# One loop body in another order on all four engines, with transposes and a mask product split over two halves of TensorE's rows

## The chip, the cores and the metric

The kernel runs on one core of one Trainium2 chip. The metric is the device time of one execution in microseconds (us). TensorE is the matmul engine (PE in the profile, its weight loads PEld), VectorE is DVE, ScalarE is ACT, GpSimd is POOL, and SyncE (SP) issues transfers.

## The reference

Two parts run one after the other on a hidden state of 4 batches x 1024 tokens x 128 channels, all in float32. The first is a recurrent memory layer. The change doesn't touch it. The second is a transformer of six layers; nearly all of the time is there:

```python
def attn_layer(x, Wqkv, qs, ksc, Wo):
    q, k, v = jnp.split(x @ Wqkv, 3, -1)          # 16 heads of 64
    q = l2norm(q) * qs
    k = l2norm(k) * ksc
    q = q * cos * scale + rotate_half(q) * sin * scale
    k = k * cos * inv + rotate_half(k) * sin * inv
    out = local_attention(q, k, v)                # windows of 32, own and previous one
    return out @ Wo

def ffn_layer(x, g, bln, W1, b1, W2, b2):
    xn = (x - mu) / jnp.sqrt(var + 1e-05) * g + bln
    a, gate = jnp.split(xn @ W1 + b1, 2, -1)
    return a * jax.nn.gelu(gate, approximate=False) @ W2 + b2
```

Both layers add their input again. A token attends to its own window of 32 tokens and the one before it.

## The kernel before

`stream` computes the transformer. A tile is one window of 32 tokens of all four batches, so 128 tokens; 32 windows x 6 layers make 192 tiles. Each engine has one `body(n)`, which `drive` writes out six times, then runs in a loop of two bodies, then writes out six times more. The work of a tile is spread over several bodies (a software pipeline): body n projects tile n, transposes queries and keys of tile n-1, and works on the attention of tiles n-1 to n-3 and the feed-forward part of tiles n-3 to n-5. Nothing else orders the work: each engine runs its body as it is written, and semaphores (`wait(engine, name, tile, loop)`) hold an instruction until the named step of that tile is done.

One body has these steps on TensorE (names of the tiles as in the profile):
- three projections (`project`, L491, R<-wqkv,xt): 128 tokens x 1024 columns each, for queries, keys and values;
- four sets of transposes (`transposes`, L497, R<-ident,...): rotated_q, rotated_k, probs and attn_out, each eight blocks of 128x128 float32 through a product with the identity;
- the mask (L567, R<-maskb,identb): two bfloat16 products of 128x512 that put the attention mask into the accumulator; then the scores (L574, R<-keys_t,queries_t) and probabilities times values (L587, R<-values_ring,probs_t), 64 small products each, which use a block of 64 rows and 32 columns of the array;
- Wo (L538), the centring product (L592), the variance (L609), and the three products of the feed-forward part: gate (L551), hidden (L600) and down (L519).

ACT squares queries and keys (q_squares, k_squares), copies the transposed tiles and the values out of the accumulators (queries_t, keys_t, probs_t, values_raw, attn_out_t), and takes logarithm and exponential for every normalisation, the exponential of the scores and the GELU. DVE sums (q_sums, k_sums), scales (normed_q, normed_k), takes row maxima and sums of the softmax, and adds the residuals (MS after attention, XS at the end of a layer). POOL copies the tile's input (xt) and rotates queries and keys in six passes of 128x1024: for each of q and k a product with the sine table (normed to rotated), one with the cosine table (in place in normed), and a sum. SP moves the values to a ring in SBUF with eight transfers a tile, and loads the next layer's weights.

The accumulators are R0, R2, R4 (1024 columns, two banks each) and b6, b7 (one bank each). Before, R4 takes queries, then transposed probs, then the attention output; R2 takes keys, values and transposed attn_out; R0 takes transposed q, transposed k and the scores.

Of the kernel before, what the change touches and what calls it, by code (L numbers as in the profile page):

```python
# [21 lines left out]
P = 128  # L22
# [5 lines left out]
def transformer(nc, x_mid, Wqkv, q_scale, k_scale, Wo, ln_g, ln_b, W1, b1, W2, b2,  # L28
# [7 lines left out]
    B = 4  # L36
# [10 lines left out]
    with ExitStack() as ctx:  # L47
# [22 lines left out]
        identb = sb("identb", [P, P], BF16)  # L70
# [27 lines left out]
def prep(nc, e):  # L98


    (XS, MS, w1, b1c, b2c, qks, ident, ones, identb, maskb, R0, R2, b6) = (e[k] for k in (
        "XS", "MS", "w1", "b1c", "b2c", "qks", "ident", "ones", "identb", "maskb", "R0", "R2", "b6"))
# [4 lines left out]
    with ExitStack() as ctx:  # L107
# [57 lines left out]
        def _(dve):  # L165
            dve.memset(XS[64:128, :, 0:1], 0.0)
            dve.memset(MS[64:128, :, 0:1], 0.0)
            for g in range(GROUPS):
# [4 lines left out]
            dve.tensor_copy(identb[:, :], ident[:, :])  # L173
            dve.tensor_copy(maskb[:, :].rearrange("p (m c k) -> p m c k", m=3, c=PAIRS),
                            maskf[:, :, :].unsqueeze(2).to_broadcast([P, 3, PAIRS, 2 * WIN]))
            for l in range(LAYERS):
                dve.wait_ge(b1_mm, l + 1)
                dve.tensor_scalar(w1[:, l, :], w1[:, l, :], lng[:, l:l + 1], None, ALU.mult).then_inc(w1_scaled, 1)
# [201 lines left out]
def stream(nc, e):  # L380


    (XS, MS, tab, wqkv, wo, w1, w1_now, w2, b1c, b2c, qks, ident, center, ones, identb, maskb, R0, R2, R4, b6, b7) = (e[k] for k in (
        "XS", "MS", "tab", "wqkv", "wo", "w1", "w1_now", "w2", "b1c", "b2c", "qks", "ident", "center", "ones", "identb", "maskb",
# [8 lines left out]
    with ExitStack() as ctx:  # L393
        def sb(name, shape, dt=F32):
# [38 lines left out]
        names = ("buffers_cleared keys_cleared w1_in x_copied x_ready queries_made keys_made values_made "  # L433
# [4 lines left out]
                 "values_in_sbuf values_by_key attn_issued attn_made attn_normed attn_transposed attn_in_sbuf attn_projected "  # L438
# [8 lines left out]
        flat = lambda t: t.rearrange("p c k -> p (c k)")  # L447
        tokens = lambda t: t.rearrange("p (b i) -> p b i", i=WIN)

# [35 lines left out]
        def _(pe):  # L485
# [9 lines left out]
            def transposes(region, src, sig):  # L495
                for p in range(PAIRS):
                    mm = pe.transpose(region[:, p * P:(p + 1) * P], src[:, p * P:(p + 1) * P], ident[:, :])  # L497
                mm.then_inc(s[sig], 1)

            def body(n, par, l=None):  # L500
                if here(n, l):
                    pe.wait_ge(wqkv_in, loaded(n))
                    wait(pe, "x_copied", n, l)
                    wait(pe, "attn_normed", n - 3, l)
                    if not here(n - 3, l):
                        wait(pe, "q_normed", n - 1, l)
                    project(n, par, 0, R4, "queries_made")
                if here(n - 3, l):
                    wait(pe, "attn_normed", n - 3, l)
                    if here(n - 1, l):  # L510
                        wait(pe, "values_in_sbuf", n - 1, l)
                    else:
                        wait(pe, "attn_in_sbuf", n - 4, l)
                    transposes(R2, attn_out, "attn_transposed")
                if here(n - 5, l):
# [5 lines left out]
                    mm.then_inc(s["ffn_projected"], 1)  # L521
                if here(n - 1, l):
                    wait(pe, "q_rotated", n - 1, l)
                    wait(pe, "variance_logged", n - 4, l)
                    if not here(n - 4, l):
                        wait(pe, "maxima_subtracted", n - 2, l)
                    transposes(R0, rotated_q, "q_transposed")
                if here(n, l):
                    wait(pe, "attn_in_sbuf", n - 3, l)
                    if not here(n - 3, l):  # L530
                        wait(pe, "values_in_sbuf", n - 1, l)
                    project(n, par, 1, R2, "keys_made")
                if here(n - 3, l):
                    pe.wait_ge(wo_in, loaded(n - 3))
                    wait(pe, "attn_in_sbuf", n - 3, l)
                    wait(pe, "mid_normed", n - 4, l)
# [1122 lines left out]
```

## Time and profile before

| | |
|---|---|
| time, median of 3 runs | 3624.46 us (3623.54 to 3626.12) |
| the profiled execution's own time | 3625.06 us |
| its span, first to last instruction | 3623.2 us |
| TensorE busy | 3346.1 us (92%) |
| POOL busy | 2968.6 us (82%) |
| DVE, ACT busy | 2664.5, 2633.0 us |
| mean granted clock of TensorE | 0.948 of 2.4 GHz |

The span is 1.86 us shorter than the time of the same execution. "Busy" counts the time in which an engine has at least one instruction in work; a matmul that waits in TensorE's pipeline behind others is busy too, so a busy TensorE says that it was never without work, not that it worked at its peak. Start times of consecutive groups tell how long a group holds the engine, and that is what is added up below.

### The profile page before, as it was taken

Reading aid. Unit: us, or ns where it says so; the run is one execution under the profiler, and the core shown is the slowest. Engines: PE = TensorE matmul, PEld = TensorE weight load, DVE = VectorE, ACT = ScalarE, POOL = GpSimd, SP = SyncE. Lnnn points to the kernel's source line nnn. Section 1 sums busy time; section 2 is a strip of 40 time slices with the busy share of each in tenths; the row PEclk is TensorE's granted clock in tenths of the full one; section 3 lists DMA queues with packets and bytes.
Section 4 is the critical chain, followed back from the end, with each engine's and each line's share of the span. In section 5 each row is a group of like instructions: output and inputs, shape, how many; then the busy total and the mean of one; then the engine's idle time right before and its main releaser. Section 6 shows DMA issues by size and latency. Waiting matters only on the chain. (4 is left out here: it accounts for less than half of the span.)

```text
span 3623.2 us, 163560 instructions
## 1 busy us (share of the span) xinstructions
PE 3346.1 (92%) x68276; PEld 2607.2 (72%) x68276; DVE 2664.5 (74%) x4444; ACT 2633.0 (73%) x4161; POOL 2968.6 (82%) x1763
## 2 busy tenths in 40 slices
PE   3760789999999999999999999999999999999994
PEld 1550467777777777777777777777777777777773
DVE  6565567777777777777777777777777777777775
ACT  3432367777777787777777787777777787777774
POOL 0321679999999999999999999999999999999991
PEclk8565899999999999999999999999999999999996
DMA  0004011111211111211111211111111111111111
GB/s 26 2 4 156 24 41 31 35 29 35 64 35 30 33 33 31 70 29 35 29 35 36 63 33 31 35 29 46 53 35 30 33 33 49 35 29 35 29 35 53
DMA packets 95860, 138.46 MB, mean 38 GB/s; under 512 B 31808, under 2 KB 40000, under 8 KB 94528
## 3 DMA queue, kind: packets, MB, share of 16 engines
q1 hardware_dynamic: 90096, 132.26, 14.4%
q10 hardware_dynamic: 5712, 5.49, 0.4%
q8 instruction: 34, 0.56, 0.1%
q14 instruction: 18, 0.15, 0.0%
HBM read 30.82 MB, written 4.19 MB: 10 GB/s over the span
## 5 line engine op out<-in xcount | busy, mean ns | idle before, releaser
L491 PE MATMUL R<-wqkv,xt 128*128 (+1 forms) x2304 | 1091.7, 597 | 13.0 <-POOL xt L781 6.6
L491 PEld LDWEIGHTS R<-wqkv,xt 128*128 128x128 f32 x2304 | 395.8, 192 | 296.8 <-issue 282.4
L795 POOL TENSOR_TENSOR rotated_k<-normed_k,scaled_tables 128x1024 f32<-128x1024 f32 x192 | 455.3, 2371 | 183.9 <-DVE normed_k L710 183.9
L792 POOL TENSOR_TENSOR rotated_q<-normed_q,scaled_tables 128x1024 f32<-128x1024 f32 x192 | 454.7, 2368 | 52.4 <-POOL scaled_tables L785 18.9
L799 POOL TENSOR_TENSOR rotated_q<-rotated_q,normed_q 128x1024 f32<-128x1024 f32 x192 | 453.5, 2362 | 15.1
L803 POOL TENSOR_TENSOR rotated_k<-rotated_k,normed_k 128x1024 f32<-128x1024 f32 x192 | 452.3, 2356 | 15.1
L801 POOL TENSOR_TENSOR normed_k<-normed_k,scaled_tables 128x1024 f32<-128x1024 f32 x192 | 454.7, 2368 | 0.0
L797 POOL TENSOR_TENSOR normed_q<-normed_q,scaled_tables 128x1024 f32<-128x1024 f32 x192 | 454.3, 2366 | 0.0
L538 PEld LDWEIGHTS b<-attn_out_t,wo 128*128 128x128 f32 x3072 | 372.9, 192 | 91.0 <-issue 91.0
L681 ACT ACTIVATE attn_out_t<-R 128x1024 f32<-128x1024 f32 x192 | 197.7, 1030 | 291.1 <-PE R L497 291.1
L538 PE MATMUL b<-attn_out_t,wo 128*128 128x128 f32 x3072 | 374.0, 275 | 0.4 <-issue 0.4
L642 ACT ACTIVATE keys_t<-R 128x1024 f32<-128x1024 f32 x192 | 197.0, 1026 | 197.4 <-PE R L497 197.4
L728 DVE TENSOR_REDUCE row_max<-R 128x16 f32<-128x1024 f32 x192 | 235.1, 1225 | 134.4 <-PE R L574 134.4
L710 DVE TENSOR_TENSOR normed_q<-R,q_rnorm 128x1024 f32<-128x1024 f32 x192 | 235.2, 1225 | 119.8 <-ACT q_rnorm L623 119.8
L574 PEld LDWEIGHTS R<-keys_t,queries_t 64*32 64x32 f32 x24576 | 254.2, 105 | 83.7 <-issue 83.7
L763 DVE SCALAR_TENSOR_TENSOR XS<-b,b2c,MS 64x128 f32 (+1 forms) x192 | 65.9, 343 | 320.5 <-PE b L519 318.1
L587 PE MATMUL R<-values_ring,probs_t 64*32 64x64 f32 x24576 | 285.5, 226 | 16.3 <-issue 15.1
L574 PE MATMUL R<-keys_t,queries_t 64*32 64x64 f32 x24576 | 285.6, 226 | 1.6 <-issue 1.5
L743 DVE TENSOR_REDUCE prob_sum<-probs 128x16 f32<-128x1024 f32 x192 | 234.2, 1220 | 64.8 <-ACT probs L665 64.8
L587 PEld LDWEIGHTS R<-values_ring,probs_t 64*32 64x32 f32 x24576 | 258.5, 105 | 24.3 <-issue 17.8
L702 DVE TENSOR_REDUCE q_sums<-q_squares 128x16 f32<-128x1024 f32 x192 | 234.2, 1220 | 42.1 <-ACT q_squares L629 39.4
L710 DVE TENSOR_TENSOR normed_k<-R,k_rnorm 128x1024 f32<-128x1024 f32 x192 | 235.1, 1225 | 35.9 <-ACT k_rnorm L623 26.0
(271 smaller groups left out, 7445.3 us busy)
## 6 DMA issues: line engine op xcount, KB each, us to landing
values_ring<-values_raw SPq DMA_DIRECT2D x1536, 64.0 KB, 2.0
wqkv<-in_Wqkv SPq DMA_DIRECT2D x6, 1536.0 KB, 6.4
wo<-in_Wo SPq DMA_DIRECT2D x6, 512.0 KB, 4.0
keys_t<-in_zeros SPq DMA_DIRECT2D x5, 512.0 KB, 3.5
w<-in_W ACTq DMA_DIRECT2D x1, 2304.0 KB, 13.3
Y<-in_hidden SPq DMA_DIRECT2D x1, 2048.0 KB, 7.3
memory_res<-in_hidden SPq DMA_DIRECT2D x8, 256.0 KB, 2.9
x_mid<-Y SPq DMA_DIRECT2D x8, 256.0 KB, 2.0
```

The costliest lines, as they stand in the source:

```text
L491: mm = pe.matmul(region[:, 512 * h:512 * h + 512], x_tile[:, par, :], wf[:, bass.ds(o, 512)], start=True, stop=True)
L538: mm = pe.matmul(b6[:, 0:P], wo[:, p * DIM:(p + 1) * DIM], attn_out_t[:, p, :], start=(p == 0), stop=(p == PAIRS - 1))
L574: mm = pe.matmul(R0[t, a * HS + p * K2:a * HS + (p + 1) * K2], queries_t[q, p, t], keys_t[q, :, p, t], start=False, stop=True, skip_group_ ...
L587: mm = pe.matmul(R4[t, o:o + DH], probs_t[q, p, t], values_ring[q, b, p * DH:(p + 1) * DH], start=True, stop=True)
L710: dve.tensor_tensor(heads(dst[:, :]), heads(region[:, :]), rnorm[:, :].unsqueeze(2).to_broadcast([P, HEADS, DH]), ALU.mult).then_inc(s[sig ...
L728: dve.tensor_reduce(row_max[:, :, :], sv, AX.X, ALU.max).then_inc(s["row_maxima"], 1)
L792: pool.tensor_tensor(Q4(rotated_q[:, :]), swapped(normed_q[:, :]), table(1), ALU.mult).then_inc(s["q_sin"], 1)
L795: pool.tensor_tensor(Q4(rotated_k[:, :]), swapped(normed_k[:, :]), table(3), ALU.mult).then_inc(s["k_sin"], 1)
L797: pool.tensor_tensor(Q4(normed_q[:, :]), Q4(normed_q[:, :]), table(0), ALU.mult).then_inc(s["q_cos"], 1)
L799: pool.tensor_tensor(rotated_q[:, :], rotated_q[:, :], normed_q[:, :], ALU.add).then_inc(s["q_rotated"], 1)
L801: pool.tensor_tensor(Q4(normed_k[:, :]), Q4(normed_k[:, :]), table(2), ALU.mult).then_inc(s["k_cos"], 1)
L803: pool.tensor_tensor(rotated_k[:, :], rotated_k[:, :], normed_k[:, :], ALU.add).then_inc(s["k_rotated"], 1)
```

## The change

The arithmetic stays the same; three things differ.

1. Each 128x128 transpose becomes two of 64 rows (`t = slice(64 * r, 64 * r + 64)`): the upper and the lower half of the array's rows, each with a 64x64 identity, write 64 columns into different banks. ACT's copies read the two banks through `halves` and `banks` instead of `flat`. A `sem_inc` on TensorE stands ahead of each set. The mask product is split in the same way: `spreadb` (64 rows used for each of the two) takes the place of `identb`.
2. The order of all four bodies: keys are projected first (into R4), then values (R2), then queries (R0); hidden and down products of tile n-5 stand between them; Wo, gate, variance and centring each run later in the pipeline; the attention output is transposed in the same body that made it, near its end. The feed-forward part ends one body later (tile n-5 instead of n-4).
3. POOL does the sine products of tile n in body n itself, at its end, and the cosine products and sums of tile n-1 at its start. A small copy of the mask (`mask_now`), set by two transfers a layer, replaces a computed mask position.

The diff in its core (the ACT, DVE and POOL bodies are only reordered, with the accumulators named anew; the rows under it show POOL's):

```diff
-        identb = sb("identb", [P, P], BF16)
+        spreadb = sb("spreadb", [P, P], BF16)
+        mask_now = sb("mask_now", [P, PAIRS * 2 * WIN], BF16)
         maskb = sb("maskb", [P, 3 * PAIRS * 2 * WIN], BF16)
...
-            dve.tensor_copy(identb[:, :], ident[:, :])
+            for q in (slice(0, WIN), slice(64, 64 + WIN)):
+                dve.tensor_copy(spreadb[q, :].rearrange("p (b i) -> p b i", b=B), ident[q, q].unsqueeze(1).to_broadcast([WIN, B, WIN]))
+            for q in (slice(WIN, 64), slice(64 + WIN, P)):
+                dve.memset(spreadb[q, :], 0.0)
...
-        flat = lambda t: t.rearrange("p c k -> p (c k)")
+        halves = lambda t: t.rearrange("p c (r k) -> p r c k", r=2)
+        banks = lambda t: t.rearrange("p (r c k) -> p r c k", r=2, c=PAIRS)
...
             def transposes(region, src, sig):
+                pe.sem_inc(s["transposes_issued"], 1)
                 for p in range(PAIRS):
-                    mm = pe.transpose(region[:, p * P:(p + 1) * P], src[:, p * P:(p + 1) * P], ident[:, :])
+                    for r in range(2):
+                        t = slice(64 * r, 64 * r + 64)
+                        o = 512 * r + 64 * p
+                        mm = pe.transpose(region[:, o:o + 64], src[t, p * P:(p + 1) * P], ident[t, t])
...
+            def free(l, *users):
+                for name, t in users:
+                    if here(t, l):
+                        wait(pe, name, t, l)
+                        return
...
+                    free(l, ("attn_normed", n - 3), ("k_in_sbuf", n - 2), ("k_normed", n - 1))
+                    project(n, par, 1, R4, "keys_made")
+                if here(n - 5, l):
+                    wait(pe, "gelu_made", n - 5, l)
+                    free(l, ("mid_added", n - 4), ("variance_logged", n - 5))
+                    for c in range(HC):
+                        mm = pe.matmul(b7[:, c * P:(c + 1) * P], w1_now[:, c * P:(c + 1) * P], normed_mid[:, :],
+                                       start=True, stop=True)
+                    mm.then_inc(s["hidden_made"], 1)
+                if here(n, l):
+                    free(l, ("attn_in_sbuf", n - 3), ("q_in_sbuf", n - 2), ("values_in_sbuf", n - 1))
+                    project(n, par, 2, R2, "values_made")
...
+                if here(n, l):
+                    free(l, ("maxima_subtracted", n - 2), ("q_normed", n - 1))
+                    project(n, par, 0, R0, "queries_made")
+                if here(n - 4, l):
+                    wait(pe, "mid_squared", n - 4, l)
+                    if l or n - 5 >= 0:
+                        pe.wait_ge(s["x_ready"], n - 5 + NW + 1)
+                    pe.matmul(b7[:, 0:P], ones[:, :], centred_squares[:, :], start=True, stop=True).then_inc(s["variance_made"], 1)
+                if here(n - 2, l):
+                    wait(pe, "exps_made", n - 2, l)
+                    free(l, ("values_in_sbuf", n), ("attn_in_sbuf", n - 3), ("q_in_sbuf", n - 2))
+                    transposes(R2, probs[:, :, :, :].rearrange("p c a k -> p (c a k)"), "probs_transposed")
+                    wait(pe, "k_rotated", n - 1, l)
+                    free(l, ("k_normed", n), ("attn_normed", n - 3), ("k_in_sbuf", n - 2))
+                    transposes(R4, rotated_k, "k_transposed")
...
+                    wait(pe, "q_rotated", n - 1, l)
+                    free(l, ("probs_in_sbuf", n - 2), ("values_in_sbuf", n), ("attn_in_sbuf", n - 3))
+                    transposes(R2, rotated_q, "q_transposed")
...
+                    wait(pe, "k_in_sbuf", n - 1, l)
+                    wait(pe, "q_in_sbuf", n - 1, l)
+                    free(l, ("q_normed", n), ("maxima_subtracted", n - 2))
+                    if par == 1:
+                        pe.wait_ge(s["keys_cleared"], loaded(n - 1))
+                        pe.wait_ge(s["mask_in"], layer(n - 1) * 32 + (window(n - 1) + (NW - 1)) // NW * 16 + 16)
+                    mask = mask_now[:, :] if par == 1 else maskb[:, 2 * HS:3 * HS]
+                    pe.sem_inc(s["mask_issued"], 1)
+                    for a in range(2):
+                        q = slice(64 * a, 64 * a + 64)
+                        pe.matmul(R0[:, a * HS:(a + 1) * HS], spreadb[q, :], mask[q, :], start=True, stop=False, skip_group_check=True)
+                    for p in range(PAIRS):
...
+                    wait(pe, "attn_normed", n - 2, l)
+                    free(l, ("q_in_sbuf", n - 1))
+                    transposes(R2, attn_out, "attn_transposed")
...
+                    free(l, ("gelu_made", n - 4))
...
+                    act.activation(halves(keys_t[:, 1 - par, :, :]), banks(R4[:, :]), ACT.Copy).then_inc(s["k_in_sbuf"], 1)
...
+                sp.wait_ge(s["scores_made"], t0 + 1)
+                sp.dma_start(mask_now[:, :], maskb[:, HS:2 * HS]).then_inc(s["mask_in"], 16)
```

TensorE, before: body 5 (the last one that is written out ahead of the loop), from the projection of the queries of tile 5 on (R4<-wqkv) to the centring product. R0, R2, R4, b6 and b7 are the accumulators.

```order
L491 MATMUL R4<-wqkv,xt 128x512 x2
L497 MATMUL R2<-ident,attn_out 128x128 x8
L519 MATMUL b7<-activated,w2 128x128 x3
L497 MATMUL R0<-ident,rotated_q 128x128 x8
L491 MATMUL R2<-wqkv,xt 128x512 x2
L538 MATMUL b6<-attn_out_t,wo 128x128 x8
L497 MATMUL R0<-ident,rotated_k 128x128 x8
L551 MATMUL b7<-normed_mid,w1_now 128x128 x3
L497 MATMUL R4<-ident,probs 128x128 x8
L567 MATMUL R0<-maskb,identb 128x512 x2
L574 MATMUL R0<-keys_t,queries_t 32x64 x64
L587 MATMUL R4<-values_ring,probs_t 32x64 x64
```

TensorE, of the change: the same body, from the projection of its queries (R0<-wqkv) to the centring product.

```order
L498 MATMUL R0<-wqkv,xt 128x512 x2
L551 MATMUL b7<-centred_squares,ones 128x128
L510 MATMUL R2<-ident,probs 128x64 x16
L510 MATMUL R4<-ident,rotated_k 128x64 x16
L565 MATMUL b7<-attn_out_t,wo 128x128 x8
L572 MATMUL b6<-normed_mid,w1_now 128x128 x3
L510 MATMUL R2<-ident,rotated_q 128x64 x16
L590 MATMUL R4<-values_ring,probs_t 32x64 x64
L606 MATMUL R0<-mask_now,spreadb 128x512 x2
L612 MATMUL R0<-keys_t,queries_t 32x64 x64
L510 MATMUL R2<-ident,attn_out 128x64 x16
L622 MATMUL b6<-MS,center 128x128
```

The products with probabilities (L590) now stand ahead of the scores, the mask between the two, and each set of transposes has 16 products of 64 columns. Between a full-array product and one on part of the rows or columns there are eight changes of shape in a body now (before probs, before Wo, before rotated_q, before L590, before the mask, before the scores, before attn_out, before centring); before there were two (before L574, after L587).

POOL, before: one body.

```order
L781 COPY xt<-XS 128x128
L785 TENSOR_TENSOR scaled_tables<-qks,tab 128x256
L792 TENSOR_TENSOR rotated_q<-normed_q,scaled_tables 128x1024
L795 TENSOR_TENSOR rotated_k<-normed_k,scaled_tables 128x1024
L797 TENSOR_TENSOR normed_q<-normed_q,scaled_tables 128x1024
L799 TENSOR_TENSOR rotated_q<-rotated_q,normed_q 128x1024
L801 TENSOR_TENSOR normed_k<-normed_k,scaled_tables 128x1024
L803 TENSOR_TENSOR rotated_k<-rotated_k,normed_k 128x1024
```

POOL, of the change: one body.

```order
L798 COPY xt<-XS 128x128
L801 TENSOR_TENSOR normed_k<-normed_k,scaled_tables 128x1024
L803 TENSOR_TENSOR rotated_k<-rotated_k,normed_k 128x1024
L805 TENSOR_TENSOR normed_q<-normed_q,scaled_tables 128x1024
L807 TENSOR_TENSOR rotated_q<-rotated_q,normed_q 128x1024
L810 TENSOR_TENSOR scaled_tables<-qks,tab 128x256
L817 TENSOR_TENSOR rotated_k<-normed_k,scaled_tables 128x1024
L820 TENSOR_TENSOR rotated_q<-normed_q,scaled_tables 128x1024
```

The same eight instructions: the first five now work on tile n-1, and the two that wait for DVE's normed_k and normed_q of tile n (L817, L820) stand last, where in the old body they stood third and fourth and worked on tile n-1.

## Rows read from the trace of the kernel before

**Rows 1.** The page, part 1: busy time of each engine.

```profile
PE 3346.1 (92%) x68276; PEld 2607.2 (72%) x68276; DVE 2664.5 (74%) x4444; ACT 2633.0 (73%) x4161; POOL 2968.6 (82%) x1763
```

**Rows 2.** Windows: length, PE, PEld, DVE, ACT, POOL busy (count), clock, DMA.

```profile
432.00:3472.00 3040.00, 3027.75 (x63026) 2379.80 (x63028) 2311.59 (x3518) 2392.13 (x3706) 2787.95 (x1485) 1.00 0.15 37
```

**Rows 3.** Timeline of PE, one body: start us, length us, engine, line, tile.

```profile
2001.76 0.83 PE L551 MATMUL b<-normed_mid,w_now 128*128 128x128 f32 x6
2002.43 1.04 PE L497 MATMUL R<-ident,probs 128*128 128x128 f32 x8
2003.30 0.59 PE L567 MATMUL R<-maskb,identb 128*128 128x512 bf16 x2
2003.83 1.48 PE L574 MATMUL R<-keys_t,queries_t 64*32 64x64 f32 x128
2005.21 1.47 PE L587 MATMUL R<-values_ring,probs_t 64*32 64x64 f32 x128
2006.61 0.49 PE L592 MATMUL b<-MS,center 128*128 x2
2006.94 1.88 PE L491 MATMUL R<-wqkv,xt 128*128 x4
2008.66 0.83 PE L600 MATMUL b<-normed_mid,w_now 128*128 128x128 f32 x6
2009.33 0.39 PE L609 MATMUL R<-centred_squares,ones 128*128 128x128 f32 x2
2009.55 1.88 PE L491 MATMUL R<-wqkv,xt 128*128 x4
...
2015.40 1.95 PE L538 MATMUL b<-attn_out_t,wo 128*128 128x128 f32 x16
2017.19 1.04 PE L497 MATMUL R<-ident,rotated_k 128*128 128x128 f32 x8
2018.06 0.83 PE L551 MATMUL b<-normed_mid,w_now 128*128 128x128 f32 x6
```

**Rows 4.** Timeline of POOL, one body, with idle time before in brackets.

```profile
2000.30 0.29 POOL L781 COPY xt<-XS 128x128 f32 x1
...
2001.43 2.37 POOL L792 TENSOR_TENSOR rotated_q<-normed_q,scaled_tables 128x1024 f32<-128x1024 f32 x1
2004.77 2.37 POOL L795 TENSOR_TENSOR rotated_k<-normed_k,scaled_tables 128x1024 f32<-128x1024 f32 x1 [0.96 <-DVE normed_k L710]
2007.09 2.37 POOL L797 TENSOR_TENSOR normed_q<-normed_q,scaled_tables 128x1024 f32<-128x1024 f32 x1
...
2016.60 0.29 POOL L781 COPY xt<-XS 128x128 f32 x1
```

**Rows 5.** Window of line 574 alone: length, PE busy (count), PEld busy (count).

```profile
2003.82:2003.90 0.08, 0.07 (x8) 0.07 (x15) 1.00 1.12 339
```

**Rows 6.** Window of line 141, products with one column: same columns.

```profile
361.80:364.00 2.20, 2.19 (x21) 2.20 (x21) 1.00 0.03 7
```

**Rows 7.** Weight loads: a transpose's (durations ns), Wo's (busy us, mean ns).

```profile
L497 PEld LDWEIGHTS R<-ident,probs x1536: 140/141/144, 421.2 to 3548.1; 128*128 128x128 f32 x192
L538 PEld LDWEIGHTS b<-attn_out_t,wo 128*128 128x128 f32 x3072 | 372.9, 192 | 91.0 <-issue 91.0
```

**Rows 8.** The page, part 5: two DVE groups; busy us, mean ns, idle before.

```profile
L710 DVE TENSOR_TENSOR normed_q<-R,q_rnorm 128x1024 f32<-128x1024 f32 x192 | 235.2, 1225 | 119.8 <-ACT q_rnorm L623 119.8
L702 DVE TENSOR_REDUCE q_sums<-q_squares 128x16 f32<-128x1024 f32 x192 | 234.2, 1220 | 42.1 <-ACT q_squares L629 39.4
```

**Rows 9.** Line 819, eight transfers a tile: length of an issue in ns, landing.

```profile
L819 SPq DMA_DIRECT2D values_ring<-values_raw x1536: 507/590/1843, 397.6 to 3544.8; - x192
...
DMA to landing us min/median/max: 1.9/2.0/3.2
```

**Rows 10.** Lines 781 and 765: durations, first and last start.

```profile
L781 POOL COPY xt<-XS x192: 283/292/310, 380.8 to 3500.2; 128x128 f32 x186, 128x128 f32<-128x128 f32 x6
L765 DVE SCALAR_TENSOR_TENSOR XS<-b,b2c,MS x192: 356/357/358, 469.0 to 3572.8; 64x128 f32 x186, 64x128 f32<-64x128 f32 x6
```

More of the change, by code:

```diff
@@ new lines, in body @@
+                if here(n - 4, l):
+                    wait(act, "variance_made", n - 4, l)
+                    act.activation(log_var[:, :], b7[:, 0:P], ACT.Ln, bias=eps[:, 0:1], scale=1.0 / DIM).then_inc(s["variance_logged"], 1)
+                    wait(act, "variance_logged", n - 4, l)
+                    wait(act, "mid_normed", n - 5, l)
+                    act.activation(rstd[:, :], log_var[:, :], ACT.Exp, scale=-0.5).then_inc(s["rstd_ready"], 1)
+                if here(n, l):
+                    wait(act, "queries_made", n, l)
+                    wait(act, "q_summed", n - 1, l)
+                    act.activation(q_squares[:, :], R0[:, :], ACT.Square).then_inc(s["q_squared"], 1)
@@ new lines, in body @@
+                if here(n - 1, l):
+                    wait(act, "k_transposed", n - 1, l)
+                    wait(act, "scores_made", n - 2, l)
+                    act.activation(halves(keys_t[:, 1 - par, :, :]), banks(R4[:, :]), ACT.Copy).then_inc(s["k_in_sbuf"], 1)
+                if here(n - 2, l):
+                    wait(act, "probs_transposed", n - 2, l)
+                    wait(act, "attn_made", n - 3, l)
+                    act.activation(halves(probs_t[:, :, :]), banks(R2[:, :]), ACT.Copy).then_inc(s["probs_in_sbuf"], 1)
@@ L714, in body @@
                 if here(n, l):
[L715 to L717 removed]
+                    square_sums(n, l, k_squares, "k_squared", k_sums, "k_summed", k_clamped, "k_logged", "k_sums_clamped")
@@ new lines, in body @@
+                if here(n - 5, l):
+                    t = n - 5
+                    w, b2 = window(t), b2c[:, bass.ds(layer(t), 1)]
+                    wait(dve, "ffn_projected", t, l)
+                    if here(t + 1, l):
+                        wait(dve, "x_copied", t + 1, l)
+                    dve.scalar_tensor_tensor(out=lower(XS, w), in0=tokens(b7[0:64, 384:512]), scalar=b2[0:64], in1=lower(MS, w),
+                                             op0=ALU.add, op1=ALU.add)
+                    dve.scalar_tensor_tensor(out=upper(XS, w), in0=tokens(b7[64:128, 384:512]), scalar=b2[64:128], in1=upper(MS, w),
+                                             op0=ALU.add, op1=ALU.add).then_inc(s["x_ready"], 1)
```

269 lines of the change are left out of this document (95 added, 174 removed).

## The prediction

> **What bounds the kernel now.** I read the page first: TensorE is busy for 92% of the span and POOL for 82% [rows 1]. These are averages over stages, so the windows come next. From 432 to 3472 us, 84% of the span, TensorE is busy 99.6% of the time at the full clock, POOL 91.7%, ACT 79%, DVE 76% [rows 2]. That stage is a loop of one body per tile, and its period is the distance of two copies of xt: 2016.60 - 2000.30 = 16.30 us [rows 4].
>
> Is the busy TensorE at its limit or waiting inside its pipeline? For that I read start times. A projection holds it 1.72 us (2008.66 - 2006.94), three products of the feed-forward part 0.67, a set of transposes 0.87, the mask 0.53, scores 1.38, probabilities times values 1.40, centring 0.33, variance 0.22, Wo 1.79 [rows 3]. One body has 3 x 1.72 + 3 x 0.67 + 4 x 0.87 + 0.53 + 1.38 + 1.40 + 0.33 + 0.22 + 1.79 = 16.30 us. The sum of the work is the period; TensorE alone bounds the loop. POOL has one idle stretch, 0.96 us ahead of the sine product of the keys, for DVE's normed_k [rows 4]. Without it POOL would need 16.30 - 0.96 = 15.34 us; that is the next limit, only 6% away.
>
> **The change part by part, TensorE.** In a projection 512 columns of each of the four records hold the array 1.72 / 4 = 0.43 us. A transposed block of 128 columns holds it 0.87 / 8 = 0.109 us, the same rate. A block of 64 columns should take 0.054. The sixteen new products of a set use two halves of the rows in turn. If both halves work at once, a set takes 8 x 0.054 = 0.44 us; one after the other it stays at 0.87. No row shows a split transpose, so this is decided by the nearest row: in the first 0.08 us of the scores 15 weight loads and 8 products begin [rows 5]. A load of 128 columns with a product of one column takes 2.20 / 21 = 0.105 us [rows 6], so 32 columns about 0.026; 15 loads one after the other would take 0.39 us, and 8 products 0.43. So more than four run at once. The array has four blocks of 32 columns, so some of them share columns and differ in their half of the rows. I take 0.44 us: it saves 4 x 0.43 = 1.72 us. The mask goes from two streams of 0.215 to two at once: 0.22, saving 0.21. The Trainium skill (TensorEngine Tiling (Array Packing), Performance Considerations) also promises a factor of two where the contraction is at most 64.
>
> Against it stand the changes of shape: eight instead of two. The mask streams 2 x 0.215 = 0.43 us but holds TensorE for 0.53 before the scores begin: 0.10 us for a change [rows 3]. On the way back, centring holds 0.33 where the equally large variance holds 0.22, and L587 has 0.02 more than L574: 0.13 us. That second one stays in the rows I add up. [...]
>
> The same page of the Trainium skill (Key Properties) says that a change of tiling mode drains TensorE. The trace agrees for the one kind of change that it has, with the 0.10 us above.
>
> TensorE's new sum: 3 x 1.72 + 3 x 0.67 + 1.79 + 0.22 + 1.38 + 1.40 + 0.33 = 12.29; with transposes 1.76 and mask 0.22, 14.27; with seven changes at 0.10 to 0.13 and the loads, 15.2 to 15.4. I take 15.3. The bounds are 14.3 (nothing lost at a change) and 15.9 (0.2 us at each).
>
> **POOL.** The same eight instructions. The cosine products and sums of tile n-1 at the start need nothing new; the sine products come 10.4 us after xt. For the keys, normed_k is ready after projection 1.9, square 1.0, sum 1.2, clamp, logarithm and exponential 0.7, product 1.2 us, some 7 us after xt with what stands between. So the 0.96 us of idle time go away and POOL's period is 15.3.
>
> **The loop through all four.** Queries are projected last. From the start of the keys' projection on TensorE: 3 x 1.72 + 2 x 0.67 + 0.22 = 6.7 to the variance; 0.2 until ACT sees it; logarithm and exponential of the variance 0.6; squares of q 1.0; on DVE q_sums 1.22 and clamp 0.2 [rows 8], then prob_sum 1.22, then normed_q 1.23: 12.5. POOL's sine product of q takes 2.3, the next xt 0.3, and TensorE's next keys start 0.1 later: 15.2 us. So three loops end within 0.15 us of each other, at 15.2, 15.3 and 15.3.
>
> What else is in order on ACT: the copy of probs_t follows q_squares and keys_t and ends about 10.4 us after the keys' start. rotated_q's transposes need it and come at about 10.6. Under 0.3 us lie there, and as little ahead of the mask, which waits for normed_q (12.5 against 12.6). I add 0.15 us for such near misses: **a period of 15.45 us**.
>
> Transfers: SP sends the values of tile n-2 only after L590 of tile n-3. Eight issues of 0.59 us and 2.0 to the last landing make about 6.4 us [rows 9]; ACT's next values_raw needs it some 6.9 us after. Hidden, by 0.5 us. The two mask transfers and the reordered weight loads have ten us or more before their first use. Ahead of the loop DVE has a few more small copies beside TensorE's products: nothing.
>
> **The sum.** From 432 to the last xt at 3500.2 us [rows 10] are 188 periods: (16.30 - 15.45) x 188 = 160 us less. From the last xt to the last XS pass 72.6 us now [rows 10]. XS comes one body later, in bodies that are only partly filled: 0 to 15 us more, I take 6. The span goes from 3623.2 to 3469 us. The profiled execution's own time lies 1.9 above its span, and the median of the runs 0.6 under that time: **3470 us**.
>
> **The rivals.**
> - *Forecast (0.68):* the three loops meet, period 15.3 to 15.6, 3436 to 3500 us.
> - *More is lost at the seams (0.18).* Changes of shape at 0.2 us, or the waits above (probs_t ahead of rotated_q, normed_q ahead of the mask, the transfer ahead of values_raw) add up on the long loop. Each was worked out to within 0.5 us. Period 15.9: 3623 - 75 + 8 + 1.3 = 3557 us. For it speaks that nothing in the new order has slack; against it that DVE and ACT are idle over 20% of the time.
> - *Slower (0.10): weight loads of the two halves come one after the other.* In the scores each load has 32 columns; here each has 128, on the same columns. Sixteen loads of 0.054 us are 0.87 a set. Then the transposes gain nothing, and TensorE has 16.30 - 0.21 + 0.7 + 0.25 = 17.0 us a body: 0.7 x 188 = 132 us more, 3762 us. It turns the sign once a set takes over 0.69 us (15.3 + 4 x 0.25 = 16.3). Against it stand the 15 loads in 0.08 us [rows 5].
> - *No change (0.04):* the split works, but a wait that I don't see gives it all back: 3624 us.
>
> The Trainium skill (TensorE: Matmul & The Clock Gate, LDWEIGHTS) speaks for the slower rival: a load takes as long as its columns say, and 32 rows take as long as 128. The trace's full-height load, 0.105 us, fits its figure of 128 / 1.2 = 107 ns. By that figure, one load at a time, a set would take 1.7 us and the period 20.4.
>
> **How the numbers follow.** The likeliest case gives 3470. From 3435 (period 15.3, nothing at the ends) to 3562 lie the forecast and nearly all of the second case; outside are the slower one, the no-change one and a little at either end, 0.18. A measurement of this kernel tells 0.2% (7 us) from nothing. Faster by more: 0.68 + 0.18 = 0.86; within 0.2%: 0.03; slower: 0.11.
>
> **What the changed profile would show.** Starts of a set of transposes and of the next group 0.44 to 0.60 us apart (right) or 0.87 and more (slower rival). POOL without the 0.96 us gap, its sine product of q beginning within 0.2 us of DVE's normed_q. TensorE with two or three waits of 0.1 us, and its share of the loop still over 95% at the full clock. If POOL or ACT shows one wait over 0.5 us in every body, or mask and scores start more than 0.5 us after L590's end, my near misses were too small.

## The result: 0.8% faster, where 4.2% was forecast

The changed kernel takes 3594.82 us (median of four runs, 3592.68 to 3597.78) against 3624.0 for the kernel before on the same chip: ratio 0.9922, 95% interval [0.9905, 0.9939]. That is 29 us less, where the prediction had 154. The sign was right, the size was not.

The page after, against [rows 1]:

```profile
span 3590.8 us, 177009 instructions
PE 3253.4 (91%) x74420; PEld 2431.6 (68%) x74420; DVE 2647.5 (74%) x4448; ACT 2629.6 (73%) x4161; POOL 2963.4 (83%) x1763
```

The loop, and what TensorE waited for in it, against [rows 2] (window; engine busy and instructions; TensorE's clock; DMA. Then line, what it waited for, us in total, times, longest):

```profile
520.00:3440.00 2920.00, 2869.28 (x67652) 2159.24 (x67651) 2248.94 (x3452) 2343.46 (x3634) 2724.10 (x1453) 1.00 0.16 38
PE R L606 <- issue: 36.3, 91, 0.5
PE R L498 <- issue: 4.3, 26, 0.2
```

TensorE was busy for 99.6% of the loop before. Now it is idle for 50.7 us of 2920, and 36.3 of them stand ahead of the mask, in every second body (91 times, those of the odd tiles). "issue" says that the profile shows no other engine as waited for.

TensorE's order of work in an odd tile's body, against [rows 3] (start, length, engine, line):

```profile
2023.85 1.88 PE L498 MATMUL R<-wqkv,xt 128*128 x4
...
2030.34 0.38 PE L551 MATMUL b<-centred_squares,ones 128*128 128x128 f32 x2
2030.65 0.71 PE L510 MATMUL R<-ident,probs 64*128 64x64 f32 x16
2031.20 0.68 PE L510 MATMUL R<-ident,rotated_k 64*128 64x64 f32 x16
2031.81 2.05 PE L565 MATMUL b<-attn_out_t,wo 128*128 128x128 f32 x16
2033.69 0.83 PE L572 MATMUL b<-normed_mid,w_now 128*128 128x128 f32 x6
2034.46 0.71 PE L510 MATMUL R<-ident,rotated_q 64*128 64x64 f32 x16
2035.10 1.49 PE L590 MATMUL R<-values_ring,probs_t 64*32 64x64 f32 x128
2036.99 0.39 PE L606 MATMUL R<-mask_now,spreadb 64*128 64x512 bf16 x2 [0.40 <-issue]
2037.31 1.56 PE L612 MATMUL R<-keys_t,queries_t 64*32 64x64 f32 x128
2038.80 0.71 PE L510 MATMUL R<-ident,attn_out 64*128 64x64 f32 x16
2039.44 0.49 PE L622 MATMUL b<-MS,center 128*128 x2
2040.05 1.98 PE L498 MATMUL R<-wqkv,xt 128*128 x4
```

Three things are to be read from start to start. A set of transposes holds TensorE 0.64 us (2035.10 - 2034.46), not 0.87 as before and not 0.44. Probabilities times values and the wait behind them hold it 1.89 (2036.99 - 2035.10), where the even body has 1.42. And the next keys come 0.61 us after the start of centring, which needs 0.33. Over the loop, two copies of xt lie 15.69 and 16.41 us apart in turn; the mean of 181 distances is 16.05, where it was 16.30 and I had said 15.45.

The first ten bodies give something back. From the first xt to the eleventh it was 168.5 us, and is 185.5. Seven of those bodies, after and before (xt of tile 3 to xt of tile 10):

```profile
421.85:561.83 139.98, 121.09 (x2709) 87.24 (x2695) 84.61 (x123) 84.86 (x132) 104.75 (x58) 0.90 0.15 40
```

```profile
420.28:549.30 129.02, 114.98 (x2335) 86.92 (x2336) 82.64 (x120) 82.48 (x127) 105.01 (x57) 0.96 0.17 43
```

TensorE is granted 0.90 instead of 0.96 of its clock there, is busy 6.1 us longer, and is idle 18.9 instead of 14.0 us. The tail is as it was: 123.2 us behind the last xt instead of 123.0.

### The profile page after: what moved, and what is told of

Same layout as the page of the kernel before. It is cut to its first block and busy times, and to the rows that moved or that the text cites. A ratio compares the mean times of both kernels' runs of the same rounds, so it can differ in the third digit from the quotient of the medians.

```text
span 3590.8 us, 177009 instructions
## 1 busy us (share of the span) xinstructions
PE 3253.4 (91%) x74420; PEld 2431.6 (68%) x74420; DVE 2647.5 (74%) x4448; ACT 2629.6 (73%) x4161; POOL 2963.4 (83%) x1763
## 5 line engine op out<-in xcount | busy, mean ns | idle before, releaser
L498 PE MATMUL R<-wqkv,xt 128*128 (+1 forms) x2304 | 1103.4, 602 | 26.2 <-POOL xt L798 13.7
L820 POOL TENSOR_TENSOR rotated_q<-normed_q,scaled_tables 128x1024 f32<-128x1024 f32 x192 | 454.3, 2366 | 158.5 <-DVE normed_q L725 158.5
L817 POOL TENSOR_TENSOR rotated_k<-normed_k,scaled_tables 128x1024 f32<-128x1024 f32 x192 | 454.9, 2369 | 47.4 <-PE R L510 24.2
L565 PE MATMUL b<-attn_out_t,wo 128*128 128x128 f32 x3072 | 398.0, 283 | 0.5 <-ACT log_var L657 0.5
L565 PEld LDWEIGHTS b<-attn_out_t,wo 128*128 128x128 f32 x3072 | 361.4, 193 | 13.7 <-issue 0.7
L782 DVE SCALAR_TENSOR_TENSOR activated<-b,b1c,gate_gelu 128x128 f32<-128x128 f32 x576 | 166.6, 345 | 258.0 <-PE b L531 258.0
L612 PE MATMUL R<-keys_t,queries_t 64*32 64x64 f32 x24576 | 319.4, 226 | 7.9 <-issue 7.9
L612 PEld LDWEIGHTS R<-keys_t,queries_t 64*32 64x32 f32 x24576 | 281.5, 105 | 58.3 <-issue 53.0
L643 ACT ACTIVATE k_squares<-R 128x1024 f32<-128x1024 f32 x192 | 196.6, 1024 | 156.9 <-PE R L498 156.9
L760 DVE TENSOR_TENSOR attn_out<-R,inv_prob_sum 128x1024 f32<-128x1024 f32 x192 | 235.2, 1225 | 97.1 <-PE R L590 97.1
L590 PE MATMUL R<-values_ring,probs_t 64*32 64x64 f32 x24576 | 285.8, 226 | 3.8 <-issue 3.8
L678 ACT ACTIVATE queries_t<-R 128x1024 f32<-128x1024 f32 x192 | 196.8, 1025 | 117.0 <-PE R L510 117.0
L652 ACT ACTIVATE values_raw<-R 128x1024 f32<-128x1024 f32 x192 | 196.5, 1023 | 95.6 <-PE R L498 95.6
L590 PEld LDWEIGHTS R<-values_ring,probs_t 64*32 64x32 f32 x24576 | 254.4, 105 | 17.1 <-issue 4.2
```

What stands on the lines that cost most here:

```text
L498: mm = pe.matmul(region[:, 512 * h:512 * h + 512], x_tile[:, par, :], wf[:, bass.ds(o, 512)], start=True, stop=True)
L565: mm = pe.matmul(b7[:, P:2 * P], wo[:, p * DIM:(p + 1) * DIM], attn_out_t[:, p, :], start=(p == 0), stop=(p == PAIRS - 1))
L590: mm = pe.matmul(R4[t, o:o + DH], probs_t[q, p, t], values_ring[q, b, p * DH:(p + 1) * DH], start=True, stop=True)
L612: mm = pe.matmul(R0[t, a * HS + p * K2:a * HS + (p + 1) * K2], queries_t[q, p, t], keys_t[q, :, p, t], start=False, stop=True, skip_group_ ...
L760: dve.tensor_tensor(attn_out[:, :].rearrange("p (c a d) -> p c a d", a=2, d=DH), R4[:, :].rearrange("p (a c d) -> p c a d", a=2, d=DH), in ...
L817: pool.tensor_tensor(Q4(rotated_k[:, :]), swapped(normed_k[:, :]), table(3), ALU.mult).then_inc(s["k_sin"], 1)
```

## The experiments

The forecasts count full periods of the loop; in the traces each is the distance between two copies of xt. "Holds" is again the time from the start of a group on TensorE to the start of the next. The profile has two records for most products (the 64 small products of the scores stand in it as x128), and a weight load for each.

**Which half of the change does what.** Four kernels: waits moved, transposes whole again, split transposes in the old order, mask whole again.

Run 1, the run-time waits earlier (`body` of TensorE):

```diff
+                if here(n - 1, l) and par == 1:
+                    pe.wait_ge(s["keys_cleared"], loaded(n - 1))
+                    pe.wait_ge(s["mask_in"], layer(n - 1) * 32 + (window(n - 1) + (NW - 1)) // NW * 16 + 16)
                 if here(n, l):
                     free(l, ("attn_in_sbuf", n - 3), ("q_in_sbuf", n - 2), ("values_in_sbuf", n - 1))
                     project(n, par, 2, R2, "values_made")
...
-                    if par == 1:
-                        pe.wait_ge(s["keys_cleared"], loaded(n - 1))
-                        pe.wait_ge(s["mask_in"], layer(n - 1) * 32 + (window(n - 1) + (NW - 1)) // NW * 16 + 16)
```

> Edit: in the bodies of odd tiles the two waits whose values are worked out at run time (keys_cleared, mask_in) stand ahead of the values' projection instead of ahead of the mask. My theory (those register operations sit between the last product of the probabilities times values and the mask, and nothing hides them there): TensorE's idle 0.40 us ahead of the mask in every second body goes, and POOL with the next xt follows, so the body of 16.41 us falls to 15.75 to 15.9 and the other stays at 15.69; mean period 15.75, 0.3 x 188 = 56 us less than the changed kernel: 3530 to 3545 us. Rival A (TensorE's sequencer is late there because it has 256 small instructions of the products behind it, whatever waits follow): the gap stays at 0.3 us or more and the time is 3590 to 3598. Rival B (POOL's own loop holds that body at 16.4): the gap ahead of the mask goes but the wait for xt grows; 3590 as well.

Measured: 3594.64 us, ratio 0.9915 [0.9899, 0.9932], the changed kernel's time. But not because nothing happened. The gap ahead of the mask is gone and the odd body takes 16.04 instead of 16.41 us. In its place comes this:

```profile
PE R L498 <- DMA mask_now<-maskb: 22.5, 5, 4.6
```

At the five layer boundaries the transfer of mask_now lands later than the new place of the wait, and these five bodies take 6.5 to 7.7 us more, 37 us together. My place was too early; neither rival is right. The 37 us cancelled the gain of 0.37 x 91 = 34 us in the total, and only the trace tells the two apart.

Run 2, whole transposes (`region[:, p * P:(p + 1) * P], src[:, p * P:(p + 1) * P], ident[:, :]` in a loop of eight, and flat copies on ACT), all else as changed.

> Edit: the changed kernel's order, mask and waits, but each set of transposes again as eight whole blocks of 128 x 128. A set then holds TensorE 0.87 us instead of 0.64, 0.24 x 4 = 0.95 us more a body, and the seams at variance, Wo and gate (0.10 each) go with three of the changes of shape. My theory (split sets save only 0.24 each, and seams take a third of it back): period 16.4 to 16.7, 3665 to 3715 us, and steps of the first written-out bodies nearer those of the kernel before, since 64 instructions fewer a body are fetched. Rival (the new order itself costs, by loops through POOL and DVE, and the split gave its full gain): period over 16.9, 3760 us or more.

Measured: 3700.82 us, ratio 1.0203 [1.0186, 1.022], period 16.66, as I had said. The new order with the split mask, without the split sets, makes the kernel 2% slower. Variance, Wo and gate hold TensorE 0.22, 1.79 and 0.67 us here; with split neighbours 0.315, 1.89 and 0.76. So a change of shape costs 0.10 us each time, as predicted. The trace also tells what keeps the first load of a set back. Run 2 keeps the increment ahead of each set, and its load runs ahead of the product; in the changed kernel the load and the product of the set at 2034.46 start together (weight loads are PEld):

```profile
2019.49 0.91 PEld L508 LDWEIGHTS R<-ident,rotated_q 128*128 128x128 f32 x8
2019.60 1.04 PE L508 MATMUL R<-ident,rotated_q 128*128 128x128 f32 x8
```

```profile
2034.46 0.58 PEld L510 LDWEIGHTS R<-ident,rotated_q 64*128 64x128 f32 x16
```

The first ten bodies take 181.8 us, near the changed kernel's 185.5, though each has 64 instructions fewer on TensorE. Fewer instructions didn't bring back the 168.5 of before, so my expectation on that was wrong.

Run 3, the kernel before with split transposes and nothing else:

```diff
             def transposes(region, src, sig):
+                pe.sem_inc(s["transposes_issued"], 1)
                 for p in range(PAIRS):
-                    mm = pe.transpose(region[:, p * P:(p + 1) * P], src[:, p * P:(p + 1) * P], ident[:, :])
+                    for r in range(2):
+                        t = slice(64 * r, 64 * r + 64)
+                        o = 512 * r + 64 * p
+                        mm = pe.transpose(region[:, o:o + 64], src[t, p * P:(p + 1) * P], ident[t, t])
```

> Edit: the kernel before, in its own order and with its own mask, with the split transposes alone. TensorE's sum there is 16.30 less 4 x 0.24 plus about 0.3 to 0.4 for seams: 15.7; POOL's limit in that order is 15.34. My theory (TensorE's sum decides, and the order adds nothing of its own): 3500 to 3530 us if no new wait appears, which would be below the changed kernel. Rival (the old order had its waits hidden by TensorE's long sets and needs the new one): waits for rotated_q, rotated_k or keys_t appear on TensorE and the period stays above 16.1, 3585 to 3625 us.

Measured: 3573.05 us, ratio 0.9853 [0.9837, 0.987], period 16.07. Faster than the changed kernel, so the new order isn't needed for the split. It missed my sum of 15.7, since in the old order nearly every set has long products on both sides: projection, down, projection, Wo and gate hold 0.09, 0.20, 0.10, 0.09 and 0.20 us more. These 0.68 us of seams, where I had 0.3 to 0.4, make up the 16.07.

Run 4, the mask as two products over 128 rows in the changed kernel.

> Edit: the changed kernel with the mask again as two products over all 128 rows. The mask holds TensorE 0.53 instead of 0.32 us, so the period goes from 16.05 to 16.2 or 16.26: 30 to 40 us more than the changed kernel, 3622 to 3636 us. Rival (body of the odd tiles isn't bound by TensorE's sum but by the loop through POOL or by the late sequencer): the 0.21 us show only in the other body, 15 to 20 us more.

Measured: 3623.92 us, ratio 0.9994 [0.9985, 1.0004]. That is within my range. The split mask is worth 29 us, all of what the changed kernel gained. But the even body has only 0.06 us of it and the odd one 0.30, where I had 0.21 in both and the rival had the whole of it in the even one:

```profile
2005.89 0.38 PE L602 MATMUL R<-maskb,spreadb 128*128 128x512 bf16 x1 [0.16 <-issue]
...
2022.04 0.38 PE L602 MATMUL R<-mask_now,spreadb 128*128 128x512 bf16 x1 [0.61 <-issue]
```

"x1" says that the trace lacks the record of the first of the two products, here in every body, so some 0.21 us of each bracket is not idle time but that product. In the even body the longer mask is paid back by the scores behind it: they hold 1.51 instead of 1.66 us.

**What is idle, and what a set costs.**

Run 5, the same two waits ahead of the gate, behind Wo's long products.

> Edit: the two waits on run-time values stand ahead of the gate product, behind Wo's 1.79 us of long products, 10 us into the body instead of 2.4. In the run with the waits ahead of the values' projection, odd bodies fell from 16.41 to 16.04 us but five bodies took 7 us more, for the transfer of mask_now. My theory: here the transfer has landed, and Wo hides the register operations; the pair of bodies falls from 32.10 to 31.4 to 31.7 us, so 0.2 to 0.35 us a tile, 3527 to 3557 us. Rival (the register operations cost the same 0.3 to 0.5 us wherever they stand, since TensorE's sequencer runs only a few products ahead; and then POOL's xt still holds the odd body at 16.04): 3558 to 3565 us.

Measured: 3557.26 us, ratio 0.9824 [0.9808, 0.9841], at the upper edge of my range. The gap is gone, the transfer is in time, the odd body has 16.03 us, the even one 15.70. What it does on the sequencer can be read in the changed kernel (PEldq is the sequencer ahead of TensorE's loads, which in the trace also has its waits, register operations and jumps; line, operation, ns):

```profile
L599 PEldq FUSED_REGOPS  x91: 214/216/220, 523.5 to 3417.1; - x91
L599 PEldq ALU_OP  x91: 36/36/36, 523.9 to 3417.4; - x91
```

```profile
L464 PEldq ALU_OP  x91: 32/32/32, 529.5 to 3419.8; - x91
L464 PEldq COMPARE_BRANCH  x91: 211/211/228, 529.6 to 3419.9; - x91
L464 PEldq FUSED_REGOPS  x91: 88/90/90, 529.9 to 3420.2; - x91
```

L599 is the mask's wait: 0.25 us of working out its value, and 0.37 from its start to the sequencer's next instruction. The loss ahead of the mask was 0.47; both waits were moved together, so the runs don't divide it further. L464 is the jump back of the loop, 0.33 us, and it stands behind the centring of the odd body. There 0.20 to 0.22 us were still lost, and the projection of keys behind it holds 0.10 more. It was my next suspect; xt, the rival, is copied 0.9 us before those keys start.

Run 6, the gate product between probabilities times values and the mask.

> Edit: the gate product stands between the probabilities times values and the mask instead of ahead of rotated_q's transposes; nothing else. My theory (the sequencer is behind after 256 small instructions; 0.67 us of long products let it catch up): the idle 0.40 us ahead of the mask goes, and the scores fall from 1.66 to 1.5 or below in both bodies; against it one more seam of 0.10 and a later gelu. Period 15.75 to 15.9, 3540 to 3570 us. Rival (the scores' extra comes from the change of shape, not from the sequencer): scores stay at 1.5 to 1.66 and the time is 3575 to 3600. Second rival (gelu 1.4 us later makes activated or attn_out_t late): 3600 to 3650 us.

Measured: 3652.95 us, ratio 1.0089 [1.0072, 1.0106]. The idle 0.40 us goes and the scores fall from 1.66 to 1.53, so the first part came out: with a long product between them the register work ahead of the mask no longer shows. But the transposes of rotated_q now come up 0.76 us earlier, and wait for ACT to copy probs_t out of the same place (TensorE, then ACT):

```profile
2014.12 2.05 PE L565 MATMUL b<-attn_out_t,wo 128*128 128x128 f32 x16
2016.55 0.71 PE L510 MATMUL R<-ident,rotated_q 64*128 64x64 f32 x16 [0.38 <-issue]
```

```profile
2014.52 1.01 ACT L668 ACTIVATE keys_t<-R 128x1024 f32<-128x1024 f32 x1
2015.42 1.02 ACT L672 ACTIVATE probs_t<-R 128x1024 f32<-128x1024 f32 x1
```

The copy ends at 2016.44, the set starts at 2016.55, though rotated_q was there at 2013.91: "issue" can hide such a wait too. Period 16.40. This is the near miss that the prediction named; it had 0.3 us of room, and the gate was that room. None of my three cases here had it; the dearest ended at 3650.

Run 7, a probe: rotated_k's set twice, the increment ahead of rotated_q's set twice.

> Probe of two prices in one kernel, read from the trace: the transposes of rotated_k are issued twice into the same place (32 instead of 16 products, no seam between them), and the semaphore increment ahead of rotated_q's transposes stands there twice. Theory of the prediction (halves in parallel, 0.054 us a pair): the rotated_k group holds TensorE 0.44 us more than the 0.61 to 0.64 of the changed kernel. My theory now: the pairs come at 0.062, so 0.50 more, and the rest of the 0.64, 0.14, is the seam. The second increment adds under 0.03 us if the seam is the change of shape, 0.05 to 0.10 if it is the increment. The time rises by some 0.5 to 0.55 us a body, 3595 + 95 = 3690.

Prices first, in a body without a stall:

```profile
2051.63 1.20 PE L509 MATMUL R<-ident,rotated_k 64*128 64x64 f32 x32
2052.76 2.05 PE L564 MATMUL b<-attn_out_t,wo 128*128 128x128 f32 x16
...
2055.41 0.71 PE L509 MATMUL R<-ident,rotated_q 64*128 64x64 f32 x16
2056.06 1.49 PE L589 MATMUL R<-values_ring,probs_t 64*32 64x64 f32 x128
```

The doubled set holds 1.13 instead of 0.64: 0.49 us for 16 more products, 0.062 a pair. The second increment adds nothing (0.64). So 0.14 of a set is the seam, and the seam is the shape, not the increment, as the loads of run 2 say too. The time (4104 us in the profiled execution, 4271 in the only other) is over 400 us above my 3690; that is told under the unexpected.

Run 8, the old order with both splits (run 3, and the changed kernel's mask, its transfers and its wait).

> Edit: the order of the kernel before, with split transposes and with the split mask (with mask_now, its transfers and its wait). In the old order with split transposes alone a period is 16.07 us, of which probabilities' transposes hold 0.87 with 0.16 of idle time ahead of the unsplit mask. My theory: transposes and mask then have one shape, 0.64 + 0.32 instead of 0.87 + 0.31, 0.22 us less: period 15.85, 3530 to 3540 us, faster than the changed kernel by 55 to 65. Rival (the run-time value of mask_in is laid open here as in the changed kernel, 0.4 us in every second body): 16.05, 3570 us.

Measured: 3540.22 us, ratio 0.9775 [0.9757, 0.9793]. Bodies of 15.75 and 16.00 us in turn. The even body is 0.10 under my sum, for the probabilities' set has no seam ahead of a mask of its own shape (it holds 0.55, not 0.64). The odd one is near the rival's 16.05, with 0.24 us of the register work laid open.

**The rest of the idle time, and the halves.**

Run 9, run 8 with the two waits ahead of the transposes of rotated_k, behind Wo.

> Edit: the old order with both splits, and the waits on run-time values ahead of the transposes of rotated_k, behind Wo's long products. Without the move every second body there has 0.24 us more between the transposes of the probabilities and the mask (16.00 against 15.75 us). My theory (register operations laid open; nothing else waits in this order): both bodies take 15.75, 0.125 x 185 = 23 us less than the old order with both splits: 3512 to 3525 us. Rival (another wait takes its place, as xt did in the new order): 3530 to 3541 us.

Measured: 3517.5 us, ratio 0.9718 [0.9697, 0.974], the fastest of all. Period 15.753 in both bodies, and TensorE without a gap:

```profile
600.00:3400.00 2800.00, 2800.00 (x66193) 2070.40 (x66194) 2203.57 (x3380) 2292.47 (x3555) 2668.99 (x1423) 1.00 0.16 39
```

Run 10, run 5 with TensorE's loop cut elsewhere:

```diff
-            drive(pe, body)
+            front(PEEL, 0)
+            with pe.Fori(PEEL, TILES - 3, 2) as n:
+                back(n, 0, True)
+                front(n + 1, 1, True)
+                back(n + 1, 1, True)
+                front(n + 2, 0, True)
```

(`front` is the body up to the queries' projection, `back` the rest.)

> Edit: new order with the waits ahead of the gate, and on TensorE alone the jump back of the loop stands behind the queries' projection instead of behind the centring product (the loop runs from the variance of tile n to the queries of tile n + 2; two bodies more are written out at the end). In the run with the waits ahead of the gate, the keys' projection of every second body starts 0.22 us late, though xt has been there since 0.9 us before. My theory (the jump back and its register operations follow 256 + 32 small instructions, so that nothing hides them): the 0.22 us go, both bodies take 15.7, period 15.70 to 15.76, 3557 - 0.11 to 0.16 x 185, plus up to 8 us for colder code at the end: 3530 to 3545 us. Rival (the keys wait for their own semaphores, attn_normed or x_copied, and not for the jump): period stays 15.86, 3555 to 3565 us.

Measured: 3538.76 us, ratio 0.9767 [0.9749, 0.9786]. Both bodies 15.70 us, centring holds 0.33 in both, and no wait of TensorE is left in the loop. The jump was the 0.22 us, and the 0.10 of the keys' projection with it. Of the 0.16 x 185 = 30 us, 13 are lost behind the last xt (134.2 us instead of 121.5 in run 5), where more bodies are written out now; I had allowed 8.

Run 11, the changed kernel with the loops over `r` and `p` exchanged in `transposes`.

> Edit: the changed kernel, but in each set all eight products of the upper half of the rows come first and then all eight of the lower half, instead of in turn. Theory (neighbours on different halves work at the same time; that is the gain of the split): a set then takes 16 x 0.054 + 0.1 = 0.95 to 1.0 us instead of 0.64, period 16.05 + 4 x 0.33 = 17.4, 3830 to 3850 us, slower than the kernel before. Rival (64-column products are issued at 0.031 us each whatever half they are on): no change, 3590 to 3600 us.

Measured: 3740.62 us, ratio 1.0331 [1.031, 1.0351].

```profile
2010.42 1.01 PE L510 MATMUL R<-ident,rotated_q 64*128 64x64 f32 x16
2011.36 1.49 PE L590 MATMUL R<-values_ring,probs_t 64*32 64x64 f32 x128
```

The set holds 0.94 us instead of 0.64. Halves in turn do work side by side; one after the other, a product takes 0.05 to 0.06 us (0.94 / 16, with and without the seam). The total rose less than I said: the lower half of one set runs beside the upper half of the next, where the sets of probabilities and rotated_k meet (the two overlap in the trace), and the period is 16.85, not 17.4.

## Why the prediction was wrong

**What was right of the mechanism.** The halves work side by side (run 11), a change of shape costs 0.10 us (run 2), POOL's gap ahead of the keys' sine product went (another stands ahead of the queries', for normed_q) and POOL doesn't bound the loop, and the long loop through all four was well put: normed_q ends 12.26 or 12.45 us after the keys' start in run 5, where I had 12.5. The slower rival, loads one after the other, is out; it was also priced too low, since sixteen of the 0.105 us loads of [rows 6] would be 1.7 us a set and not 0.87. Of the 125 us between 3470 and 3595, the loop has nearly all: it gave 45 us (181 periods at 16.05 instead of 16.30), where I had 160. My 188 periods were seven too many: between 432 and 549 us the bodies of the kernel before take 16 to 23 us each, so that stretch was never 16.30 a body. The period itself is 0.60 us off, which the first three steps below add up to: 0.24 + 0.16 + (0.35 - 0.15).

**First failed step: "I take 0.44 us" for a set.** I scaled 0.109 us of a block of 128 columns to 0.054. A pair takes 0.062 (run 7), so four sets cost 4 x 0.06 = 0.24 us more. The seams, 15.3 - 14.27 = 1.03 us in my sum, came out right in size: variance, Wo, gate, mask and scores have 0.10 each and the four sets some 0.54, about 1.06. But no run shows the sum's term for the loads behind an increment (some 0.25 us): a second increment adds nothing (run 7), and behind an increment the first load still runs ahead where the shape stays (run 2). What the runs show in its place is a larger seam, 0.14 us, at a set.

**Second: 1.38 us for the scores, taken over from [rows 3] unchanged.** There they stand behind long products and the mask; now they stand behind 128 loads and 128 products, with waits and the short mask between, and hold 1.66. One seam is 0.10 of it. The other 0.16 go when TensorE idles or streams before them (1.50 in the odd bodies, 1.53 in run 6, 1.51 behind the whole mask of run 4). A sequencer that comes late would explain it, but that is argued: in the old order the probabilities times values follow the 256 small instructions of the scores at once and hold 1.40. With these two, 15.3 + 0.24 + 0.16 = 15.70, and run 10, which has no wait at all, measures 15.70.

**Third: "I add 0.15 us for such near misses".** The 0.35 us between 15.70 and 16.05 are waits, and neither is a near miss that I named (one of those, probs_t, came true only in run 6). Run 5 takes away 0.19 with the value of mask_in, run 10 0.16 with the jump back. I had counted a wait as free if the data is there, and it was there: normed_q and queries_t were both done 0.75 us and more before the mask began. Working out the value of a wait, and jumping, take the sequencer's own time, 0.25 and 0.33 us, and in these runs it was hidden only behind long products (Wo in run 5, the gate in run 6, a projection in run 10). The Trainium skill (Advanced Engine Details and Errata, Control Flow Timing) gives a compare-and-branch some 108 ns; the trace has 211 on TensorE and 45 to 56 on the others, so the measurement decides.

**Fourth: the start of the stage, which I put at nothing.** "0 to 15 us more, I take 6" was meant for the tail, and the tail gave 0.2. The start gave 13 (17 in the first ten bodies, less 4 for an earlier first xt). 6 of the 17 are the first three bodies: POOL now does its whole body for tile 0 before it copies xt of tile 1 (15.15 us instead of 0.23 between the two). The other 11 are the seven bodies shown above: 140 us in the changed kernel, against 129 before. The split doesn't make them long (137 us in run 2 without it, 127 in run 3 with it). The new order alone doesn't either, for run 7 has it, and the most instructions of all, and takes 125 (xt of tile 3 to xt of tile 10):

```profile
424.82:549.75 124.93, 113.87 (x2709) 84.48 (x2697) 83.09 (x121) 84.94 (x130) 104.98 (x57) 0.97 0.17 45
```

What goes with the length in every kernel here is how often the granted clock falls from 2.4 to 1.2 GHz in these bodies. It falls twice before and in runs 3, 7 and 9, which take 125 to 129 us, and four or five times in all others, which take 132 to 146 (the 132 is run 8, in the old order). In the changed kernel each fall comes within 4 us of the start of a wait of about 2 us for "issue". But the kernel before has waits of 2 us there with no fall behind them. Why the clock falls behind some and not behind others, and why more often in most kernels of the new order, was not tried and stays open.

**What the change as a whole was worth.** Split transposes alone bring 1.5% (run 3), both splits 2.3% (run 8), and with two waits moved 2.8% (run 9). The new order gains 0.05 us a tile once both of its gaps are closed (15.70 against 15.75) and loses 20 us in the first ten bodies (run 10 against run 9), and the other cut of the loop that it needs loses 13 in the tail, so it costs more than it brings.

## What to carry to other kernels

Where TensorE's sum of work is the period, time an instruction's neighbours too: behind the long runs of small products in this kernel, most of the time of a run-time wait value and of a loop jump was paid. Put those behind long products, and as late as the data that they wait for allows. Test a reorder and a split apart before joining them; here the one hid two thirds of what the other gave. And where a move changes nothing in the total, look for two effects of opposite sign.

## What was not expected of the hardware

TensorE's loop can be too long to stay loaded. The changed kernel has some 1490 loads and products in two bodies (2 x 67652 / 2920 x 32.1), run 7 has 64 more. The DMA queues of the changed kernel and of run 7 (packets, MB):

```profile
q8 instruction: 36, 0.59, 0.1%
```

```profile
q8 instruction: 334, 5.47, 0.6%
```

Run 7 fetches instructions throughout, and TensorE waits for them in the loop, with a clock of 0.96 instead of 1.00 beside it (600 to 3400 us):

```profile
PE R L498 <- issue: 128.2, 44, 5.4
PE R L611 <- issue: 57.8, 48, 2.0
PE b L621 <- issue: 41.4, 24, 2.2
PE R L605 <- issue: 30.7, 75, 0.4
```

The mean period is 18.9 instead of 16.05 + 0.49 = 16.54. That the fetches are the cause can be read pair by pair: of 87 passes through the loop of two bodies, 26 have no instruction packet in them and take 33.10 us (median), just 2 x 16.54; the 31 with one packet take 37.6 us and the 30 with eight 41.9. All 97 waits of TensorE over 0.8 us in the loop have a packet within the 3 us before them or in them. A packet is 5.47 MB / 334 = 16.4 KB. The Trainium skill (Advanced Engine Details and Errata, ISA Cache) gives a line of 16 KB for 256 instructions and 128 KB on TensorE; the packet's size agrees, and how many lines the loop may fill was not measured. A change that adds instructions to a long loop can cost far more than their own time, all at once.
